# Graph attention layer: TensorE aggregates first in each pair of edge tiles, then transposes and masks, then scores

## The chip, the core and the metric

The kernel runs on one core of a Trainium2 chip. A core has five engines with instruction queues of their own: TensorE (PE), VectorE (DVE), ScalarE (ACT), GpSimd (POOL) and SyncE (SP, which here only starts transfers). They meet through semaphores. The metric is device microseconds (us) of one execution. PE's clock has two levels, and the profile gives the granted one as a share of full speed.

## The reference, cut to what matters

A node array x (3125 x 256) is normalised and goes through three graph layers over 50000 edges, and then through a mixture of experts. Nearly all the time of the graph part is in the edges. Each edge attends between the 4 heads of its source node and the 4 heads of its target node, and the messages are summed by source node:

```python
Q, K, V = ...                                   # nodes x 4 heads x 64, from hidden
scores = einsum('ehd,egd->ehg', Q[src], K[tgt]) / sqrt(64)
attn = softmax(scores, axis=-1)                 # 4 x 4 for each edge
msg = einsum('ehg,egd->ehd', attn, V[tgt]).reshape(-1, 256) + Ee[et]
m = segment_sum(msg @ Wo.T + bo, src)
hidden = relu(layer_norm(hidden + m))
```

## The kernel before, in words

The edges are sorted by windows of 16 source nodes and laid out in tiles of 128 edges. Two tiles are a pair. A layer has 294 pairs, in 24 turns of 12 pairs (`PAIRS`) and one of 6 (`LASTP`). The stage that works on them is `e_phase`, and each engine has its own one, written out by hand; a turn is a loop body. There are three layers, so the stage runs three times, with a node update (`uq_phase`, `uf_phase`) after each.

For a pair, the work is this:

- POOL gathers the key and value rows of 2 x 128 target nodes with two indirect transfers (line 591) into one of 12 places. Before it overwrites a place it waits until the aggregation of the pair that was there is done.
- PE transposes the keys (`key`, line 1606, 4 instructions); ACT copies the result to `kt_s` (`keys`, line 1355).
- PE puts a mask into the bank of the scores (`mask`, line 1610, 2 instructions), then adds queries times keys (`scores`, line 1636, 8 instructions).
- DVE takes the maximum over the window (`best`, line 881), and for each group of four pairs the largest score and the difference from it (`largest`, line 887, and `shifted`, line 891).
- ACT takes the exponential for a group of four pairs (`exps`, line 1370).
- DVE sums, inverts and multiplies for the group (`weights`, lines 896 to 900), and spreads a pair's attention over the window (`spread`, line 910, into `att`).
- PE multiplies `att` with the values (`aggregate`, line 1646, 8 instructions); ACT brings the sums out (`sums_out`, line 1362, into `stage`), and DVE adds them to the window (`add`, line 939).

The engines are skewed against each other by fixed numbers of pairs. In iteration p of a turn PE transposes pair p+1, masks and scores pair p and aggregates pair p-6 (`LAG`). ACT copies keys p, prepares the queries of p+1, and brings out the sums of p-7. On top of that, ACT takes the exponentials of a group at the end of its iterations 1, 5 and 9:

```python
for p in range(pairs):
    keys(p, at)
    ...                                  # queries(p + 1)
    sums_out((p - AL) % PAIRS, ...)
    if p % GP == 1 and (p > 1 or not first):
        exps(GP, ...)
```

DVE does, in step q: `best(q)`; in the steps 0, 4 and 8 `weights` of the group that the exponentials belong to; `spread(q - 4)`; in every fourth step `largest` and `shifted`; and two `add`s of pair q-7. So the pair aggregated in iteration p (p-6) was spread in step p-2, and the first of its group is spread in the steps 0, 4 and 8, right behind `weights`. In step 7 DVE loads the 24 window numbers of the turn into registers (line 929), and ACT does the same in its iteration 11 (lines 1380 to 1382).

PE's waits: `keys_masks` waits for `score_read` (the bank of pair p-3 is read) and for `gathered`; `aggregate` waits for `att_ready` (spread of pair p-6) and `staged` (sums of pair p-8 brought out); `scores` waits for `kT_ready` (the copy of keys p).

Of the kernel before, what the change touches and what calls it, by code (L numbers as in the profile page):

```python
# [49 lines left out]
PAIRS = TILES // 2  # L50
# [3 lines left out]
LAG = 6  # L54
# [34 lines left out]
def build(nc, A, out):  # L89
    ctx = ExitStack()  # L90
    with ctx:
# [1414 lines left out]
        def _(pe):  # L1506
# [84 lines left out]
            def update(l, n, ring):  # L1591
                dst, at = u_bank(l, n), l * NT + n + 1
                if n == 0:
                    pe.wait_ge(S.score_read, 4 + (l + 1) * EP)
                pe.wait_ge(S.u_turned, 2 * at)
                if n >= ring:
                    pe.wait_ge(S.hT_ready, (l + 1) * NT + n - ring + 1)
                for c in range(KC):
                    mm(dst[:, 0:D], aggT[:, n % RA, c, :], wo[:, c, :], start=(c == 0), stop=False, skip_group_check=True)  # L1599
                mm(dst[:, 0:D], cntT[:, n, :], eewo[:, :], start=False, stop=True, skip_group_check=True).then_inc(S.u_done, 1)  # L1600

            def e_phase(l):
                def key(p, u, c):
                    t = 2 * p + u
                    o = u * D + c * P
                    return pe.transpose(bank[3 + p % 2][:, o:o + P], kv[:, t // UB, t % UB, c * P:(c + 1) * P], ident[:, :])  # L1606

                def mask(p, u):
                    m = 2 * (p % 4) + u
                    mm(bank[p % 3][:, u * D:(u + 1) * D], oh[:, p // 4, 1, :],  # L1610
                       maskc[:, m:m + 1, :].to_broadcast([P, H, DH]),
                       start=(u == 0), stop=False, skip_group_check=True)

                def keys_masks(k, landed, p, at, here):
                    if p is not None:
                        pe.wait_ge(S.score_read, at[p + 1])
                        if p % 4 == 0:
                            pe.wait_ge(oh_landed[p // 4], here[p // 4 // 2])
                    for u in range(2):
                        if k is not None:  # L1620
                            pe.wait_ge(gathered[2 * k + u], landed)
                        for c in range(KC):
                            if k is not None:
                                ins = key(k, u, c)
                            if u == 0 and p is not None:
                                mask(p, c)
                    if k is not None:
                        ins.then_inc(S.kT_done, 1)

                def scores(p, at):  # L1630
                    bk = bank[p % 3]
                    pe.wait_ge(S.kT_ready, at[p])
                    for u in range(2):
                        for c in range(KC):
                            o = u * D + c * P
                            ins = mm(bk[:, o:o + P], kt_s[:, p % 2, u, c, :], qbd[:, p % 4, u, :],  # L1636
                                     start=False, stop=(c == KC - 1), skip_group_check=True)
                    ins.then_inc(S.score_done, 1)

                def aggregate(p, ready):  # L1640
                    pe.wait_ge(S.att_ready, ready)
                    pe.wait_ge(S.staged, ready)
                    for t in (2 * p, 2 * p + 1):
                        b, u, o = t // UB, t % UB, t % 2 * P
                        for g in range(0, H, 2):
                            ins = mm(bank[6 + p % 2][:, o:o + P], kv[:, b, u, D + g * DH:D + (g + 2) * DH],  # L1646
                                     att[:, b % 2, u, :, g:g + 2, :].rearrange("p s g h -> p g s h"),
                                     start=(g == 0), stop=(g == H - 2), skip_group_check=True)
                    ins.then_inc(S.agg_done, 1)

                def turn(i, first, last):
                    pairs = LASTP if last else PAIRS
                    at = [pe.snap(l * EP + i * PAIRS + p + 1) for p in range(pairs + 1)]
                    here = [pe.snap((l * (NTURN - h) + i + 1) * 16) for h in range(2)]
                    ahead = pe.snap((l * NTURN + i + 2) * 16)
                    for p in range(pairs):
                        if p + 1 < pairs:
                            keys_masks(p + 1, here[(p + 1) * 2 // PAIRS], p, at, here)
                        elif not last:
                            keys_masks(0, ahead, p, at, here)  # L1660
                        else:
                            keys_masks(None, None, p, at, here)
                        if p >= LAG or not first:
                            aggregate((p - LAG) % PAIRS, at[p])
                        scores(p, at)

                keys_masks(0, pe.snap((l * NTURN + 1) * 16), None, None, None)
                turn(0, True, False)
                with nc.tensor.Fori(1, NTURN - 1) as i:
                    turn(i, False, False)  # L1670
                turn(NTURN - 1, False, True)
                for p in range(LAG):
                    aggregate((LASTP - LAG + p) % PAIRS, pe.snap(l * EP + EP + p + 1))
                    if p == 0:
                        for n in range(EARLY):
                            update(l, n, 3 if l == L - 1 else 4)
# [291 lines left out]
```

## Time and profile before

| | |
|---|---|
| three runs, median (lowest to highest) | 3551.34 us (3551.07 to 3551.55) |
| the profiled execution's own time | 3552.97 us |
| its span, first to last instruction | 3551.2 us |
| mean granted clock of PE | 0.981 |
| instructions | 90047 |

The span is read in stages. The three edge stages lie at about 480 to 1230, 1355 to 2095 and 2220 to 2970 us; ahead of them is the sorting, between them the node updates, and behind them the experts. In the views, PE's busy time is modelled: one matmul of 128 columns is listed with some 275 ns, while the next one begins after about 0.11 us, so starts are the better measure.

### The profile page before, as it was taken

The numbers are of one execution on the slowest core, as the hardware profiler recorded it, in microseconds if no ns is written. First come the engines' busy times: TensorE is split into PE (matmuls) and PEld (weight loads), VectorE is DVE, ScalarE is ACT, GpSimd is POOL, SyncE is SP. The second block draws the span as 40 slices with busy tenths as digits, with TensorE's granted clock in tenths as the row PEclk, the third lists the DMA queues.
The fourth block names the chain that finished last, engine by engine and source line by source line (L and its number), as shares of the span: only waits on it lengthen the run. The fifth ranks groups of instructions, "written<-read, shape, count | busy, mean of one in ns | idle before, by whom it ended". The sixth has DMA issues, their size and how long they took to land.

```text
span 3551.2 us, 90047 instructions
## 1 busy us (share of the span) xinstructions
PE 3347.6 (94%) x26410; PEld 2995.3 (84%) x26411; DVE 2494.7 (70%) x7437; ACT 2590.8 (73%) x7998; POOL 2314.4 (65%) x2522
## 2 busy tenths in 40 slices
PE   7998889999999998999999999999999998779998
PEld 3444669999999957999999976899999997679998
DVE  9999557788787865777878875678787778821111
ACT  3777668888888757888888866788888884434443
POOL 3666047777777765777777775777777776534443
PEclk9999989999999999999999999999999999889999
DMA  2000367777777537777777744777777775356664
GB/s 83 1 1 1 108 234 216 213 215 216 216 216 217 170 113 218 216 216 217 215 215 216 216 140 139 215 216 216 216 216 216 217 215 182 120 185 180 184 186 113
DMA packets 263953, 630.83 MB, mean 178 GB/s; under 512 B 55135, under 2 KB 127766, under 8 KB 255511
## 3 DMA queue, kind: packets, MB, share of 16 engines
q0 software_dynamic: 160416, 477.58, 47.6%
q1 hardware_dynamic: 103431, 152.05, 12.8%
q8 instruction: 41, 0.67, 0.1%
q14 instruction: 65, 0.53, 0.0%
HBM read 577.53 MB, written 52.03 MB: 177 GB/s over the span
## 4 chain that ended last, share of the span: by engine, by line
PE 74%; DVE 16%; issue 5%; DMA 2%; ACT 2%; DVEq 1%; POOL 0%; ACTq 0%; SPq 0%; POOLq 0%
PE bank L1646 19%; PE bank L1636 18%; PE bank L1606 8%; PE bank L1839 6%; PE bank L1851 5%; PE bank L1610 4%; PE bank L1582 4%; DVE arena L783 2%; PE bank L1599 2%; DVE att L910 2%; PE bank L1576 2%; DVE arena L772 2%; DVE sc L881 2%; DVE arena L762 1%; PE bank L1532 1%
## 5 line engine op out<-in xcount | busy, mean ns | idle before, releaser
L591 POOL DMA_INDIRECT arena<-kv_d,gidx x1764 | 1671.1, 947 | 724.8 <-issue 653.9
L1646 PE MATMUL bank<-att,arena 128*128 128x128 f32 x7056 | 945.9, 277 | 39.7 <-DVE att L910 36.0
L1636 PE MATMUL bank<-qbd,kt_s 128*128 128x128 f32 x7056 | 936.0, 276 | 0.0
L1646 PEld LDWEIGHTS bank<-att,arena 128*128 128x128 f32 x7056 | 858.7, 192 | 62.6 <-DVE att L910 55.0
L1636 PEld LDWEIGHTS bank<-qbd,kt_s 128*128 128x128 f32 x7056 | 862.7, 193 | 0.0
L881 DVE TENSOR_REDUCE sc<-bank 128x32 f32<-128x512 f32 x882 | 606.9, 688 | 231.5 <-PE bank L1636 228.6
L1606 PE MATMUL bank<-ident,arena 128*128 128x128 f32 x3528 | 729.6, 275 | 18.8 <-DMA arena<-kv_d,gidx 17.7
L1355 ACT ACTIVATE kt_s<-bank 128x512 f32<-128x512 f32 x882 | 526.5, 597 | 162.6 <-PE bank L1606 148.0
L910 DVE TENSOR_TENSOR att<-bank,oh 128x512 f32<-128x512 f32 x882 | 602.8, 684 | 27.6 <-PE bank L1646 1.6
L939 DVE TENSOR_TENSOR arena<-stage,arena 128x64 f32 x1764 | 405.4, 230 | 195.7 <-DVE arena L939 111.3
L1606 PEld LDWEIGHTS bank<-ident,arena 128*128 128x128 f32 x3528 | 472.5, 142 | 48.9 <-DMA arena<-kv_d,gidx 18.3
L1362 ACT ACTIVATE stage<-bank 64x128 f32<-64x128 f32 x1764 | 478.5, 271 | 37.4 <-PE bank L1646 10.3
L1350 ACT ACTIVATE qbd<-arena 64x64 f32 x1764 | 441.6, 250 | 87.3 <-issue 76.9
L1351 ACT ACTIVATE qbd<-arena 64x64 f32 x1764 | 449.4, 255 | 20.5
L1610 PE MATMUL bank<-maskc,oh 128*128 128x256 bf16 x1764 | 435.1, 274 | 0.0
L573 POOL DMA_INDIRECT rec_d<-arena x211 | 203.9, 966 | 152.2 <-DVE arena L800 94.0
L1270 DVE TENSOR_TENSOR arena<-bank,arena 128x256 f32<-128x256 f32 x56 | 23.8, 425 | 356.4 <-PE bank L1851 356.4
L1290 ACT ACTIVATE arena<-arena 128x592 bf16<-128x592 f32 x180 | 125.6, 775 | 127.8 <-DVE arena L803 127.8
L675 POOL DMA_INDIRECT out<-arena,row_at x56 | 90.8, 1622 | 188.0 <-DVE arena L1274 185.0
L1839 PE MATMUL bank<-xT,arena 128*128 128x128 f32 x1792 | 211.0, 276 | 0.0
L1839 PEld LDWEIGHTS bank<-xT,arena 128*128 128x128 f32 x1792 | 206.3, 193 | 0.2 <-ACT xT L1487 0.2
L1479 ACT ACTIVATE arena<-bank,arena 128x128 f32<-128x128 f32 x448 | 121.6, 384 | 113.5 <-PE bank L1839 113.3
(245 smaller groups left out, 4153.7 us busy)
## 6 DMA issues: line engine op xcount, KB each, us to landing
arena<-in_pack SPq DMA_DIRECT2D x56, 1030.0 KB, 5.3
arena<-kv_d,gidx POOLq DMA_INDIRECT x1764, 3.7
oh<-oh_d SPq DMA_DIRECT2D x219, 64.0 KB
kv_d<-arena SPq DMA_DIRECT2D x50, 256.0 KB, 2.0
xin<-hid_d SPq DMA_DIRECT2D x75, 128.0 KB, 2.2
arena<-in_w SPq DMA_DIRECT2D x8, 1024.0 KB, 8.7
kv_d<-arena SPq DMA_DIRECT2D x5, 1280.0 KB, 5.7
hid_d<-arena SPq DMA_DIRECT2D x50, 128.0 KB, 2.0
```

Of the source, the lines that this page charges most:

```text
L591: pool.indirect_dma_start(kv[:, t // UB, t % UB, :], None, kv_d, bass.IndirectOffsetOnAxis(gidx[:, h, t - h * HT:t - h * HT + 1], 0),).the ...
L881: dve.tensor_reduce(sc[:, 2 * m:2 * m + 2], bank[q % 3][:, :].rearrange("p (t g s h) -> p t g h s", t=2, g=H, s=W), AX.X, ALU.max).then_in ...
L910: dve.tensor_tensor(att[:, b, u:u + 2].rearrange("p t s g h -> p t s (g h)"), at_s[:, 2 * m:2 * m + 2].rearrange("p t g h -> p t (g h)").u ...
L1350: act.activation(qbd[0:DH, p % 4, u, 0:64], q, ACT.Copy)
L1351: act.activation(qbd[DH:P, p % 4, u, 64:128], q, ACT.Copy)
L1355: act.activation(kt_s[:, p % 2], bank[3 + p % 2][:, :].rearrange("p (u c n) -> p u c n", u=2, n=P), ACT.Copy).then_inc(S.kT_ready, 1)
L1362: ins = act.activation(stage[r * DH:(r + 1) * DH, p % 3].rearrange("p u (h s) -> p u h s", h=H), bank[6 + p % 2][r * DH:(r + 1) * DH, 0:2 ...
L1606: return pe.transpose(bank[3 + p % 2][:, o:o + P], kv[:, t // UB, t % UB, c * P:(c + 1) * P], ident[:, :])
L1610: mm(bank[p % 3][:, u * D:(u + 1) * D], oh[:, p // 4, 1, :], maskc[:, m:m + 1, :].to_broadcast([P, H, DH]), start=(u == 0), stop=False, sk ...
L1636: ins = mm(bk[:, o:o + P], kt_s[:, p % 2, u, c, :], qbd[:, p % 4, u, :], start=False, stop=(c == KC - 1), skip_group_check=True)
L1646: ins = mm(bank[6 + p % 2][:, o:o + P], kv[:, b, u, D + g * DH:D + (g + 2) * DH], att[:, b % 2, u, :, g:g + 2, :].rearrange("p s g h -> p ...
L1839: ins = mm(bank[1 + 2 * (p % 2) + h // 4][:, (h % 4) * P:(h % 4 + 1) * P], w1s[:, p, c * HID + h * P:c * HID + (h + 1) * P], xT[:, p % 2, ...
```

## The change

The three steps of an iteration of PE in the edge stage change places. The same instructions with the same waits are issued.

```diff
                     for p in range(pairs):
+                        if p >= LAG or not first:
+                            aggregate((p - LAG) % PAIRS, at[p])
                         if p + 1 < pairs:
                             keys_masks(p + 1, here[(p + 1) * 2 // PAIRS], p, at, here)
                         elif not last:
                             keys_masks(0, ahead, p, at, here)
                         else:
                             keys_masks(None, None, p, at, here)
-                        if p >= LAG or not first:
-                            aggregate((p - LAG) % PAIRS, at[p])
                         scores(p, at)
```

The orders of the other engines, the buffers and the semaphores are unchanged.

## Rows read from the trace of the kernel before

**Rows 1.** The page's first part: busy us, share of the span, instructions.

```profile
PE 3347.6 (94%) x26410; PEld 2995.3 (84%) x26411; DVE 2494.7 (70%) x7437; ACT 2590.8 (73%) x7998; POOL 2314.4 (65%) x2522
```

**Rows 2.** Windows, one stretch: length, busy us of PE, PEld, DVE, ACT, POOL, clock, DMA.

```profile
700.00:800.00 100.00, 98.70 (x880) 96.67 (x879) 80.17 (x212) 86.36 (x298) 75.62 (x81) 1.00 0.74 215
```

**Rows 3.** Waits of PE, whole span: us in total, times, longest.

```profile
PE bank L1646 <- DVE att L910: 36.0, 76, 2.9
...
PE bank L1606 <- DMA arena<-kv_d,gidx: 17.7, 19, 3.2
```

**Rows 4.** Timeline of PE, iterations 4 to 6 of a turn: start, length, instruction.

```profile
985.99 0.27 PE L1606 MATMUL bank<-ident,arena 128*128 128x128 f32 x1
...
986.65 1.06 PE L1646 MATMUL bank<-att,arena 128*128 128x128 f32 x8
987.54 1.06 PE L1636 MATMUL bank<-qbd,kt_s 128*128 128x128 f32 x8
988.43 0.27 PE L1606 MATMUL bank<-ident,arena 128*128 128x128 f32 x1
...
991.53 1.06 PE L1646 MATMUL bank<-att,arena 128*128 128x128 f32 x8
```

**Rows 5.** Timeline of ACT in the same turn, exponentials and copy 5.

```profile
979.35 0.31 ACT L1370 ACTIVATE ex<-sx 128x128 f32<-128x128 f32 x1
...
986.85 0.60 ACT L1355 ACTIVATE kt_s<-bank 128x512 f32<-128x512 f32 x1 [0.34 <-PE bank L1606]
...
988.98 0.31 ACT L1370 ACTIVATE ex<-sx 128x128 f32<-128x128 f32 x1
```

**Rows 6.** Timeline of DVE in the same turn, steps 0 and 4.

```profile
979.69 0.38 DVE L896 TENSOR_REDUCE sm<-ex 128x32 f32<-128x128 f32 x1 [0.19 <-ACT ex L1370]
...
988.70 0.69 DVE L881 TENSOR_REDUCE sc<-bank 128x32 f32<-128x512 f32 x1 [0.41 <-PE bank L1636]
989.32 0.38 DVE L896 TENSOR_REDUCE sm<-ex 128x32 f32<-128x128 f32 x1
...
990.54 0.69 DVE L910 TENSOR_TENSOR att<-bank,oh 128x512 f32<-128x512 f32 x1
```

**Rows 7.** Timeline of PE, iteration 10 of the same turn.

```profile
1000.64 0.27 PE L1606 MATMUL bank<-ident,arena 128*128 128x128 f32 x1
...
1001.78 1.16 PE L1646 MATMUL bank<-att,arena 128*128 128x128 f32 x8 [0.32 <-DVE att L910]
1002.77 1.06 PE L1636 MATMUL bank<-qbd,kt_s 128*128 128x128 f32 x8
```

**Rows 8.** Timeline of ACT, iteration 11 and the next copy.

```profile
1001.57 0.60 ACT L1355 ACTIVATE kt_s<-bank 128x512 f32<-128x512 f32 x1
...
1004.27 0.56 ACT L1362 ACTIVATE stage<-bank 64x128 f32<-64x128 f32 x2
...
1005.09 0.60 ACT L1355 ACTIVATE kt_s<-bank 128x512 f32<-128x512 f32 x1
```

**Rows 9.** Timeline of DVE, from step 7 to the spread of step 8.

```profile
995.96 0.69 DVE L881 TENSOR_REDUCE sc<-bank 128x32 f32<-128x512 f32 x1 [0.63 <-PE bank L1636]
...
1001.03 0.69 DVE L910 TENSOR_TENSOR att<-bank,oh 128x512 f32<-128x512 f32 x1
```

**Rows 10.** Timeline of PE, three of its longer waits for `att`.

```profile
520.40 1.16 PE L1646 MATMUL bank<-att,arena 128*128 128x128 f32 x8 [1.81 <-DVE att L910]
...
1231.45 1.16 PE L1646 MATMUL bank<-att,arena 128*128 128x128 f32 x8 [1.05 <-DVE att L910]
...
1376.60 1.16 PE L1646 MATMUL bank<-att,arena 128*128 128x128 f32 x8 [2.00 <-DVE att L910]
```

**Rows 11.** Windows of PE: length, busy us, granted clock, DMA share, GB/s.

```profile
521.40:525.50 4.10, 4.10 (x25) 0.58 0.43 120
...
1376.60:1382.00 5.40, 5.40 (x48) 1.00 0.70 206
```

**Rows 12.** Timeline of POOL, two gathers in a row.

```profile
999.82 0.95 POOL L591 DMA_INDIRECT arena<-kv_d,gidx  x1 [0.30 <-issue]
...
1001.07 0.95 POOL L591 DMA_INDIRECT arena<-kv_d,gidx  x1 [0.30 <-issue]
```

## The prediction

> **What bounds the kernel now.** I read the page's engine shares first, then the windows of the edge stage, then the list of PE's waits, and then the timelines of PE, ACT and DVE over one turn side by side. The shares name PE [rows 1]. The windows confirm it where the change is: in 100 us of the edge stage PE is busy for 98.70 us at the full clock, ACT for 86.36 and DVE for 80.17 [rows 2]. The list of waits shows how little PE stands still in the whole span: 36.0 us for `att` in 76 times, and 17.7 us for gathers in 19 [rows 3]. The PE timeline gives the pace: transposes and masks take 0.66 us (985.99 to 986.65), the aggregation 0.89, the scores 0.89, together 2.44 a pair [rows 4]. A turn of 12 pairs would be 29.3 us without a wait.
>
> POOL is close behind. Its gathers start 1.25 us apart [rows 12], so the 24 of a turn take 30.0 us. The turn as it stands is about 29.9 (29.3 and a wait of 0.6, below). So there is nearly nothing to win on PE: POOL would hold the pace a little above that.
>
> **The change part by part.** Nothing is added or removed, and no transfer is issued by PE. In each iteration the aggregation (0.89) moves ahead of the transposes and masks (0.66). PE's own work stays 2.44 us a pair. The scores stay where they were in the iteration, since both steps ahead of them still are. Two things shift against them: `aggregate` wants its `att` 0.66 us earlier, and the transposes, and with them all that ACT does behind the copy of the keys, come 0.89 us later. Both pull at the same chain, because the exponentials stand behind a copy of keys in ACT's order: copy 4k+1 (its transposes are in PE's iteration 4k), queries, sums, exponentials, then on DVE `weights` and `spread`, then PE's aggregation in iteration 4k+2.
>
> The chain's length, from the first transpose of iteration 4: to the copy on ACT 0.86 (985.99 to 986.85) [rows 4, 5]; copy to exponentials 2.13 (986.85 to 988.98) [rows 5]; exponentials to the sum on DVE 0.34 (979.35 to 979.69, where DVE was waiting for them) [rows 5, 6]; sum to the end of the spread 1.91 (989.32 to 990.54, plus 0.69) [rows 6]; end of the spread to the aggregation 0.06 (1001.72 to 1001.78) [rows 7, 9]. Together 5.30 us. Before, the aggregation of iteration 6 stands two iterations and 0.66 behind that transpose, 5.54 us (985.99 to 991.53) [rows 4]. So the chain had 0.24 us to spare, and that alone is why this wait is hidden now.
>
> After the change I count from the start of the aggregation. The transposes of iteration 4 start 0.89 in, the chain ends at 0.89 + 5.30 = 6.19, and the aggregation of iteration 6 is due at 2 x 2.44 = 4.88. It waits 1.31 us. A wait also costs a slow restart: behind one, the scores start 0.99 after the aggregation and not 0.89 (1001.78 to 1002.77) [rows 7], so 0.10 more. Waiting on PE stops everything queued behind it, transposes, scores and so the copies and maxima of the next pairs, so nothing is caught up while it lasts, and the next group of four pairs meets the same chain. From the aggregation of iteration 2 to that of 6 it is 2.54 + 2.44 + 6.19 = 11.17 us in place of 9.76: 1.41 more.
>
> Iteration 10 has a second chain, through DVE's loading of its window numbers: the maximum of step 7 starts 2.64 us into iteration 7 (995.96 against 1000.64 less 3 x 2.44) and the spread of step 8 ends 5.76 after it [rows 7, 9]. With the 0.06 that is 8.46 from the start of iteration 7, so 2.54 + 8.46 = 11.00 from the aggregation of iteration 6. The chain through ACT gives 11.17 again and ends last. 1.41 more.
>
> From iteration 10 to iteration 2 of the next turn ACT is in arrears. Its copy 11 starts 0.99 + 0.86 = 1.85 after the aggregation of iteration 10; iteration 11 takes it 3.52 (1001.57 to 1005.09, with its register loads) [rows 8]; iteration 0 takes 2.13. So copy 1 starts at 7.50, later than its transposes allow (near 6.9). Then 2.13, 0.34, 1.91 and 0.06 follow: the aggregation of iteration 2 starts at 11.94 in place of 9.76, 2.18 more. A part of it falls on iteration 0, whose `staged` comes at 1.85 + 3.26 (1004.27 and 0.56 against 1001.57) + 0.06 = 5.17 while it is due at 4.98 [rows 8]; some 1.8 fall on iteration 2.
>
> What hides where it costs nothing: the scores still find their keys (copied by 2.5 us into the iteration before, wanted at 2.44 + 1.55), the masks wait for a maximum of three pairs back, and the gathers' condition, an aggregation done, comes earlier in an iteration; with a longer turn POOL's 30.0 us are no longer close.
>
> Sum of a turn: 1.41 + 1.41 + 2.18 = 5.00. Before, the turn shown loses 0.48 at iteration 10 (1001.78 against 1000.64 + 0.66) and 0.10 for the restart, 0.6 [rows 7]. Net 4.4 us. Each of the three places occurs 24 times a layer, 72 in all: 72 x 4.4 = 317. The first group of a layer has no wait of iteration 2 ahead of it, so 3 x 1.41 fall away: 313 us.
>
> At this place the weight loads matter a little. The restart of 0.10 is what the rows show after a wait [rows 7]. The Trainium skill (TensorE: Matmul & The Clock Gate, section "Architectural detail: the array is 16x 32x32, not 1x 128x128") says that TensorE's queue can pull weight loads ahead of matmuls in flight. If that reached across the new waits, 216 x 0.10 = 22 us would fall away from the sum; I go by the row.
>
> **The clock.** PE's waits grow to a length at which its clock sometimes fell. Behind a wait of 1.81 us the clock's mean was 0.58 over the next stretch of 4.10 us; behind one of 2.00 it stayed at 1.00, and a wait of 1.05 stands among full-speed work [rows 10, 11]. One fall costs about 4.10 x 0.42 = 1.7 us, and all of it is on the chain, since the next four iterations of PE are. The waits of iterations 6 and 10 will be listed with about 1.15 us (1.31 less the 0.16 that the modelled end of the matmul before covers: 0.48 was listed as 0.32), which is near the wait that had no fall; those of iteration 2 with about 1.6, between none in one and one in two. Bounds: no fall, 0, and a fall at all 216, 367 us. I take a third of the 72 of iteration 2: 24 x 1.7 = 41 us.
>
> Against the profiled execution's own 3552.97 us (span 3551.2) this gives 3552.97 + 313 + 41 = 3907; against the median of the runs, 1.6 below it, 3905.
>
> **The rivals.**
>
> Vector, not Scalar, sets the time of `att`. Then the later copies don't count, and only the lost cover does. For it speaks that in step 4 the sum on DVE started right behind the maximum (988.70, then 989.32), without waiting for the exponentials [rows 6]. Against it: the exponentials had started just 0.34 before that sum, so there was nothing to spare. Its price: iteration 6 gets `att` at 2.71 + 0.62 + 1.91 + 0.06 = 5.30 against 4.88, 0.42; iteration 10, 8.46 - 7.32 = 1.14; iteration 2 by the same cover about 0.8. With three restarts 2.7 a turn, net 2.1, times 72: 151, so 3702 us.
>
> The clock falls at every new wait. Then 313 + 367, so 4231 us. For it speaks the fall behind the 1.81 us wait, against it the wait of 2.00 without one [rows 10, 11]. The Trainium skill has a rule to this effect (same page, section "A second HAM failure mode: psum-queue depth-cycling"): a TensorE that idles briefly but often between groups of matmuls was seen to swing between its two clocks. By that rule this rival holds; the traced wait of 2.00 us disagrees with it as a rule for each wait.
>
> Nothing changes, 3551 us. That holds if the chain had more than 0.89 + 0.66 = 1.55 us to spare at all three places. The timelines show 0.24 at one [rows 4, 6] and a wait already at another [rows 7].
>
> It gets faster. An aggregation that is issued earlier in its iteration frees its place in the value buffer 0.66 us sooner, POOL gathers sooner, and the 17.7 us that PE waits for gathers go [rows 3]. It decides only where the spare time above is over 1.55 us, and POOL's 30.0 us a turn then stop it there: 3551 - 18 = 3533 us.
>
> **How the numbers follow.** The chain through ACT: 0.81. Vector sets it: 0.06. The clock at every wait: 0.06. No change: 0.04. Faster: 0.03. The likeliest gives 3905. Its range: below, the arrears of ACT at the turn's end are hidden (0.77 x 72 = 55) and no clock falls (41), so 3809, and 9 for the durations, 3800; above, a third of all 216 waits bring a fall (72 x 1.7 = 122 in place of 41), 3986, and 0.16 us more at each of the 216 places, 4020. That holds about 8 in 10 of all. A measurement of this kernel tells 0.2% from no change. Slower by more: 0.81 + 0.06 + 0.06 = 0.93; within: 0.04; faster: 0.03.
>
> **What would show it.** In the profile after: PE's waits for `att` rise from 36.0 us in 76 times to about 72 x (1.15 + 1.15 + 1.6) = 280 us in some 216; the sum on DVE (line 896) waits for the exponentials three times in a turn for near 0.9 us; POOL waits for PE's aggregations; a turn takes 34.3 us; PE is busy for some 87 us of 100 in the edge stage. If the waits stand only at iteration 10, or are near 0.4 at iteration 6, Vector sets the time. If the clock of these stretches is well under 1.00, the clock's share was too small here. If the turn is still 30 us, the chain wasn't as tight as read.

## The result and the profile after

The changed kernel takes 3859.25 us (median of 8 runs, 3856.32 to 3861.55) against 3551.05 (8 runs) for the kernel before. The ratio is 1.0868 with a 95% interval of 1.0856 to 1.0880, so 308 us slower. The forecast was 3905 with a range of 3800 to 4020. The profiled execution took 3857.47 us, with a span of 3855.7.

The page's first line of the changed kernel shows the same instructions on every engine with busy times within 1.5% of before, and that PE's share has fallen from 94% to 88% [rows 1]. (PE's listed time rises a little, since the modelled ends of matmuls run into the waits.) The stretch from 700 to 800 us has 88.11 us of PE where it had 98.70 [rows 2]; the columns are those of that row.

```profile
PE 3397.4 (88%) x26410; PEld 3014.3 (78%) x26411; DVE 2514.8 (65%) x7437; ACT 2590.1 (67%) x7998; POOL 2314.3 (60%) x2522
```

```profile
700.00:800.00 100.00, 88.11 (x770) 85.28 (x770) 70.83 (x183) 74.78 (x258) 65.98 (x71) 1.00 0.66 189
```

PE's waits of the changed kernel, whole span: the wait for `att` has grown from 36.0 us in 76 times to 288.8 in 220, three in a turn, and the wait for `staged`, at iteration 0, is new in number (66 times, 5 before). The wait for gathers has shrunk by 4 us [rows 3].

```profile
PE bank L1646 <- DVE att L910: 288.8, 220, 6.2
...
PE bank L1606 <- DMA arena<-kv_d,gidx: 13.8, 13, 3.2
PE bank L1646 <- ACT stage L1362: 13.6, 66, 1.1
```

DVE's waits of the changed kernel, whole span, show who is behind it: the sum of the softmax now waits for ACT's exponentials, twice in a turn.

```profile
DVE sm L896 <- ACT ex L1370: 152.7, 145, 1.5
```

One turn on PE in the changed kernel, the aggregations that waited: iterations 2, 6, 10, then 0 and 2 of the next turn.

```profile
979.00 1.16 PE L1646 MATMUL bank<-att,arena 128*128 128x128 f32 x8 [1.57 <-DVE att L910]
...
990.18 1.16 PE L1646 MATMUL bank<-att,arena 128*128 128x128 f32 x8 [1.14 <-DVE att L910]
...
1001.35 1.16 PE L1646 MATMUL bank<-att,arena 128*128 128x128 f32 x8 [1.14 <-DVE att L910]
...
1006.67 1.13 PE L1646 MATMUL bank<-att,arena 128*128 128x128 f32 x8 [0.17 <-ACT stage L1362]
...
1013.35 1.16 PE L1646 MATMUL bank<-att,arena 128*128 128x128 f32 x8 [1.56 <-DVE att L910]
```

From 979.00 to 1013.35 a turn is 34.35 us. Before it was 29.99: the aggregation of iteration 10 started at 1001.78 [rows 7] and one turn earlier at 971.79:

```profile
971.79 1.16 PE L1646 MATMUL bank<-att,arena 128*128 128x128 f32 x8 [0.32 <-DVE att L910]
```

72 x 4.36 is 314 us, so the steady turns hold the whole loss. From PE's first transpose to its last aggregation, the three edge stages grew from 761, 752 and 753 us to 862, 855 and 855, together by 306 us, against 304.5 us of the span.

The chain itself, read from iteration 4 to iteration 6 of that turn. PE's aggregation of iteration 4 and its first transpose:

```profile
983.99 1.06 PE L1646 MATMUL bank<-att,arena 128*128 128x128 f32 x8
984.88 0.27 PE L1606 MATMUL bank<-ident,arena 128*128 128x128 f32 x1
```

ACT's copy 5, which waits for those transposes, and the exponentials behind it:

```profile
985.74 0.60 ACT L1355 ACTIVATE kt_s<-bank 128x512 f32<-128x512 f32 x1 [0.34 <-PE bank L1606]
...
987.87 0.31 ACT L1370 ACTIVATE ex<-sx 128x128 f32<-128x128 f32 x1
```

DVE's step 4, the maximum, the sum and the spread:

```profile
986.70 0.69 DVE L881 TENSOR_REDUCE sc<-bank 128x32 f32<-128x512 f32 x1 [0.42 <-PE bank L1636]
988.21 0.38 DVE L896 TENSOR_REDUCE sm<-ex 128x32 f32<-128x128 f32 x1 [0.81 <-ACT ex L1370]
...
989.43 0.69 DVE L910 TENSOR_TENSOR att<-bank,oh 128x512 f32<-128x512 f32 x1
```

The transpose starts 0.89 after the aggregation, the copy 0.86 after that, the exponentials 2.13 later, the sum 0.34, the end of the spread 1.91 (989.43 + 0.69 = 990.12), the aggregation of iteration 6 0.06 later, at 990.18. That is 6.19 us, with every link as long as before [rows 4, 5, 6, 7, 9]. Before, DVE's sum came right behind its maximum [rows 6]; now DVE stands idle for 0.81 us ahead of it.

At iteration 10 the sum still comes right behind its maximum, and the exponentials (999.04) start 0.34 ahead of it, so there the two chains end almost together:

```profile
998.63 0.69 DVE L881 TENSOR_REDUCE sc<-bank 128x32 f32<-128x512 f32 x1
999.38 0.38 DVE L896 TENSOR_REDUCE sm<-ex 128x32 f32<-128x128 f32 x1
```

### The profile page after: what moved, and what is told of

The parts are those of the page before. It is cut to its first block, busy times and chain, and to the rows that moved or that the text cites. A ratio compares the mean times of both kernels' runs of the same rounds, so it can differ in the third digit from the quotient of the medians.

```text
span 3855.7 us, 90047 instructions
## 1 busy us (share of the span) xinstructions
PE 3397.4 (88%) x26410; PEld 3014.3 (78%) x26411; DVE 2514.8 (65%) x7437; ACT 2590.1 (67%) x7998; POOL 2314.3 (60%) x2522
## 4 chain that ended last, share of the span: by engine, by line
PE 50%; DVE 20%; ACT 13%; issue 11%; ACTq 4%; DMA 1%; DVEq 1%; POOL 0%; SPq 0%; POOLq 0%
PE bank L1646 13%; PE bank L1636 7%; PE bank L1606 6%; PE bank L1839 5%; PE bank L1851 5%; DVE att L910 4%; ACT stage L1362 4%; PE bank L1582 3%; ACT qbd L1350 3%; PE bank L1610 3%; ACTq L1381 3%; ACT qbd L1351 3%; DVE sm L896 2%; DVE rc L898 2%; DVE arena L783 2%
## 5 line engine op out<-in xcount | busy, mean ns | idle before, releaser
L1646 PE MATMUL bank<-att,arena 128*128 128x128 f32 x7056 | 960.8, 279 | 303.7 <-DVE att L910 288.8
L1851 PE MATMUL bank<-arena 128*128 x896 | 202.6, 379 | 0.0
```

## The experiments

All are compared with the kernel before, run on the same chips, whose median was 3550.9 us beside four of the runs (exponentials early, transposes first, one pair more of lag, the aggregation the other way) and 3550.36 beside the other four.

**Exponentials early.** The changed kernel, with one call on ACT moved:

```diff
                         keys(p, at)
+                        if p % GP == 1 and (p > 1 or not first):
+                            exps(GP, act.snap(l * EG + i * GT + p // GP))
                         if p + 1 < pairs:
                             queries(p + 1)
...
-                        if p % GP == 1 and (p > 1 or not first):
-                            exps(GP, act.snap(l * EG + i * GT + p // GP))
```

> The changed kernel with ScalarE's exponentials moved, within their iteration, from behind the queries and sums to right behind the copy of the keys. Theory (the chain copy 4k+1, queries, sums, exponentials, spread, aggregation sets the time): the exponentials come 1.63 us earlier, VectorE's maximum of step 4 is then the later end, the wait of iteration 6 falls from 1.31 to about 0.4 us, that of iteration 10 to about 1.1 (VectorE's register loads), that of iteration 2 to about 0.3; about 2.5 us a turn and 72 turns come back: near 3680 us. Rival (only the position of the aggregation counts, VectorE sets the time): no gain, 3850 to 3870 us.

3683.0 us, ratio 1.0377 (1.0360 to 1.0394). 176 us came back without a touch on PE or DVE. The waits that are left over stand where VectorE's place sets them, in one turn of this run at iterations 6, 10 and 2 (forecast before the listing's 0.16: 0.4, 1.1 and 0.3):

```profile
1706.58 1.16 PE L1646 MATMUL bank<-att,arena 128*128 128x128 f32 x8 [0.23 <-DVE att L910]
...
1717.59 1.16 PE L1646 MATMUL bank<-att,arena 128*128 128x128 f32 x8 [0.98 <-DVE att L910]
...
1728.18 1.16 PE L1646 MATMUL bank<-att,arena 128*128 128x128 f32 x8 [0.17 <-DVE att L910]
```

Ahead of the first of them DVE's sum follows its maximum, and the maximum waits for the scores:

```profile
1704.02 0.69 DVE L881 TENSOR_REDUCE sc<-bank 128x32 f32<-128x512 f32 x1 [0.42 <-PE bank L1636]
1704.63 0.37 DVE L896 TENSOR_REDUCE sm<-ex 128x32 f32<-128x128 f32 x1
```

So in the changed order some 176 us hang on where the exponentials stand in ACT's queue. The remaining 132 us are there with the exponentials out of the way, since the aggregation has lost its cover, the transposes and masks that used to run ahead of it; PE's wait for `staged` stays as well, 14.4 us in 69 times. The rival by which VectorE alone sets the time was wrong as the cause of the whole, and right for most of the remainder.

**Transposes first.** In place of the interleaved `keys_masks`, two functions, and this order:

```diff
                     for p in range(pairs):
-                        if p >= LAG or not first:
-                            aggregate((p - LAG) % PAIRS, at[p])
                         if p + 1 < pairs:
-                            keys_masks(p + 1, here[(p + 1) * 2 // PAIRS], p, at, here)
+                            transposes(p + 1, here[(p + 1) * 2 // PAIRS])
                         elif not last:
-                            keys_masks(0, ahead, p, at, here)
-                        else:
-                            keys_masks(None, None, p, at, here)
+                            transposes(0, ahead)
+                        if p >= LAG or not first:
+                            aggregate((p - LAG) % PAIRS, at[p])
+                        masks(p, at, here)
                         scores(p, at)
```

> Order in an iteration: 4 transposes, aggregation, 2 masks, scores. The aggregation loses the 0.22 us of the two masks as cover, but the transposes end 0.22 us earlier, so the chain through ScalarE keeps its spare time. Theory: only iteration 10 (VectorE's chain) waits some 0.2 us more, 72 times: 3555 to 3570 us. Rival (the cover ahead of the aggregation counts, a third of it is lost): a third of the loss, near 3655 us.

3569.6 us, ratio 1.0054 (1.0037 to 1.0070), 19 us slower than before: at the upper end of what the chain gives (3555 to 3570), 85 us from the rival. In this run's turn the wait of iteration 10 is the only one listed, 0.54 where it was 0.32 [rows 7], 0.22 more as the two masks are worth:

```profile
1725.77 1.16 PE L1644 MATMUL bank<-att,arena 128*128 128x128 f32 x8 [0.54 <-DVE att L910]
```

**Masks first.** The same two functions with masks, aggregation, transposes, scores.

> Order in an iteration: 2 masks, aggregation, 4 transposes, scores. The aggregation gets 0.22 us of cover back, and the transposes start 0.22 us later but are not interleaved with masks, so the copy comes when it came in the changed kernel. Theory: each of the three waits of a turn is 0.22 us shorter than in the changed kernel, 216 x 0.22 = 47 us: near 3812 us. Rival (the cover counts alone): a third of the loss comes back, near 3757 us.

3812.85 us, ratio 1.0735 (1.0717 to 1.0753). The chain's 3812 is met. The waits of one turn of this run were 0.93, 1.56 and 0.94 us at iterations 10, 2 and 6, where the changed kernel has 1.14, 1.56 and 1.14. So those of iterations 6 and 10 are some 0.2 shorter, as forecast, and that of iteration 2 is not. At the turn's end it is 11.78 us from iteration 10 to iteration 2 (1710.79 to 1722.57) where it was 12.00, and the 0.22 has come off the wait of iteration 0, which is no longer listed.

```profile
1710.79 1.16 PE L1644 MATMUL bank<-att,arena 128*128 128x128 f32 x8 [0.93 <-DVE att L910]
...
1722.57 1.16 PE L1644 MATMUL bank<-att,arena 128*128 128x128 f32 x8 [1.56 <-DVE att L910]
...
1733.54 1.16 PE L1644 MATMUL bank<-att,arena 128*128 128x128 f32 x8 [0.94 <-DVE att L910]
```

Together the two runs say which half of the edit costs: with the transposes at the head, 19 us; with them behind the aggregation, 262 us. The aggregation has lost cover in both, 0.22 us in the first and 0.44 in the second, but even 0.44 and the restart of 0.10 at each of 216 places would be only 117 us.

**One pair more of lag.** The changed kernel with one constant different:

```diff
-LAG = 6
+LAG = 7
```

> The changed kernel with the aggregation one pair further behind (LAG 7 in place of 6, and the additions with it). Theory (a latency chain, nothing else): the aggregation has 2.44 us more, which is more than each of the three waits of a turn (1.3, 1.3, 1.8), so the loss goes altogether: 3540 to 3560 us, at the pace of the gathers (30.0 us a turn). Rival (the order as such costs, through restarts or PE's own work): stays above 3800 us.

3552.32 us, ratio 1.0006 (0.9996 to 1.0015). The whole loss is gone with the changed order kept, so the order as such costs nothing that shows at the pace of the gathers, 30.0 us a turn. The exponentials are still late in this run. DVE's sum waits for them as in the changed kernel (152.7 us there), but PE no longer sees it:

```profile
DVE sm L896 <- ACT ex L1370: 136.4, 211, 1.5
```

**Exponentials late.** The changed kernel with the call on ACT in iterations 2, 6 and 10 (and at the end of the last turn, where there is no such iteration):

```diff
-                        if p % GP == 1 and (p > 1 or not first):
+                        if (p % GP == 2 and (p > 2 or not first)) or (last and p == LASTP - 1):
                             exps(GP, act.snap(l * EG + i * GT + p // GP))
```

> The changed kernel with ScalarE's exponentials one iteration later (end of iterations 2, 6 and 10 in place of 1, 5 and 9), which doubles the suspected wait. Theory (latency chain): the chain grows by 2.44 us where ScalarE is on time and by 2.13 where it is in arrears, 7.0 us a turn, 72 turns: 505 us more, near 4365 us if TensorE's clock stays up behind waits of some 3.6 and 3.9 us; each fall of the clock would add about 1.7 us, 367 us if it falls behind all 216, near 4730. Rival (VectorE's place sets the time, ScalarE has room): little more than the 3859 us of the change.

4575.47 us, ratio 1.2885 (1.2864 to 1.2907), 716 us above the change. The chain accounts for 505. The other 211 are the clock, between the bounds given. One window over much of the first edge stage of this run (the columns are those of [rows 2]); the other two stages have 0.92 as well:

```profile
600.00:1450.00 850.00, 640.70 (x5081) 618.59 (x5080) 465.51 (x1208) 500.48 (x1713) 438.22 (x462) 0.92 0.52 146
```

Three waits in a row, at iterations 2, 6 and 10, show that not each brings a fall and what one costs. Behind the first the eight matmuls take 2.08 us, behind the next two 1.16.

```profile
1746.44 2.08 PE L1646 MATMUL bank<-att,arena 128*128 128x128 f32 x8 [3.59 <-DVE att L910]
...
1761.46 1.16 PE L1646 MATMUL bank<-att,arena 128*128 128x128 f32 x8 [3.58 <-DVE att L910]
...
1775.07 1.16 PE L1646 MATMUL bank<-att,arena 128*128 128x128 f32 x8 [3.58 <-DVE att L910]
```

From the second to the third it is 13.61 us, just the chain's 11.17 + 2.44; from the first to the second, with the fall, 15.02, so 1.41 more. In the next turn the clock falls behind the waits of iterations 2 and 6, and from the one (1789.22) to the other (1804.46) it is 15.24, 1.63 more. Two such falls in each of 72 turns would be 219 us, against the 211 that the chain leaves over.

**The aggregation the other way.** The kernel before, with scores ahead of the aggregation:

```diff
                             keys_masks(None, None, p, at, here)
-                        if p >= LAG or not first:
-                            aggregate((p - LAG) % PAIRS, at[p])
                         scores(p, at)
+                        if p >= LAG or not first:
+                            aggregate((p - LAG) % PAIRS, at[p])
```

> The kernel before with the aggregation moved the other way: transposes and masks, scores, aggregation. Theory: the aggregation is due 0.89 us later, so the wait of 0.6 us a turn that was left goes, but GpSimd's 24 gathers of 1.25 us take 30.0 us a turn and hold the pace: 3540 to 3555 us. Rival (TensorE alone sets the pace): 72 turns of 29.3 us in place of 29.95, near 3505 us.

3547.9 us, ratio 0.9994 (0.9984 to 1.0003): no difference. PE's matmuls have hardly a listed wait left in this run and yet its turn is no shorter. The reason shows in their starts. In about every second iteration the last two transposes begin 0.16 to 0.27 us after the instruction ahead of them, as here 0.26 (1702.64 against 1702.38), in place of 0.11. That is a wait of up to 0.16 us, which the modelled length of 0.27 covers. The list of the weight loads' waits has it, and names the gather: 68.6 us in 221 times, where the kernel before has 18.3 in 18.

```profile
1702.38 0.27 PE L1610 MATMUL bank<-maskc,oh 128*128 128x256 bf16 x1
1702.64 0.44 PE L1606 MATMUL bank<-ident,arena 128*128 128x128 f32 x2
```

```profile
PEld bank L1606 <- DMA arena<-kv_d,gidx: 68.6, 221, 3.2
```

**Two gathers less in a turn**, in that order and in the order of the kernel before. These two kernels leave out work that the result needs, so their times tell of the pace alone:

```diff
                         for t in (2 * p, 2 * p + 1):
+                            if p == PAIRS - 1:
+                                pool.sem_inc(gathered[t], 16)
+                                continue
                             pool.indirect_dma_start(
```

> Transposes and masks, scores, aggregation (as in the order of the run e4), with the two gathers of the last pair of each full turn left out, so that pair works on what lay in its place before; everything else runs as always. Theory (GpSimd's 24 gathers of 1.25 us hold that order at 30.0 us a turn): with 22 they take 27.5, TensorE's own 29.3 hold it, 72 x 0.65 = 47 us less than e4: near 3503 us. Rival (TensorE's own work is 30 us in that order): no change, 3540 to 3555 us.

3499.2 us, ratio 0.9854 (0.9838 to 0.9871), 49 us less than with all gathers. A turn takes 29.3 us, PE's own work, and PE is never listed idle in this window:

```profile
1700.00:1800.00 100.00, 100.00 (x903) 99.09 (x902) 80.56 (x214) 89.09 (x308) 71.88 (x77) 1.00 0.72 205
```

> The kernel before with the same two gathers of each full turn left out. Theory: its turn holds 29.3 us of TensorE's work and 0.6 of waits for the attention weights, which stay, and the gathers were only just beside it: 3535 to 3552 us. Rival (the gathers set the pace of the kernel before too): the turn falls to 29.3, near 3505 us.

3548.09 us, ratio 0.9994 (0.9984 to 1.0004). So in the kernel before two limits stand side by side, PE's work with its 0.7 us of waits and restarts (29.99 a turn) and POOL's 24 gathers (30.0), and neither gives anything if it is moved alone. Both together give 49 us, shown here with gathers left out. Of the kernels that do the whole work none was faster than the one before.

## Why the prediction was right, and where it was wrong

*What bounds the kernel.* Right. PE's order alone had nothing to win; the run with scores ahead of the aggregation and the two with fewer gathers show POOL's pace just behind PE's.

*The chain and its spare time of 0.24 us.* Right, link by link: 6.19 us forecast, 6.19 read. Moving the exponentials ahead in ACT's queue, moving them back and giving the aggregation one pair more each changed the time as the chain says: by -176 (forecast -180), by +716 (forecast +505, and up to 367 more by the clock), and by -307 (forecast to between 3540 and 3560 us; 3552). One reading was too kind: the prediction has a wait at iteration 10 alone in a turn of the kernel before, but iteration 2 had nothing to spare there either. Its aggregation at 981.66 shows no wait, but the restart, as the scores start 1.00 later:

```profile
981.66 1.16 PE L1646 MATMUL bank<-att,arena 128*128 128x128 f32 x8
982.66 1.06 PE L1636 MATMUL bank<-qbd,kt_s 128*128 128x128 f32 x8
```

*The three places of a turn.* Forecast 11.17, 11.17 and 11.94 us between the aggregations; read 11.18 (979.00 to 990.18), 11.17 and 12.00. Listed waits forecast 1.6, 1.15 and 1.15; read 1.57, 1.14 and 1.14. The wait of iteration 0 for `staged` is there but was put too low: forecast 0.19 late, it came 0.34 late (1006.67 against 1003.89 and 2.44), of which 0.17 is listed. The sign named for DVE was wrong in part: its sum was to wait for the exponentials three times in a turn for near 0.9 us, and it waits twice, for 1.31 and 0.81. At iteration 10 the prediction's own two chains were only 0.17 apart (11.17 and 11.00), too little for such a wait. POOL's wait for PE's aggregations, a sign too, rose from 67.9 us to 332.1.

*The sum of 313 us.* 308 by the medians, 305 by the spans. The turn before was 29.99 and not 29.88, by the restart of iteration 2, and the turn after 34.35 and not 34.28, so these two slips nearly cancel; 4 us of waits for gathers are given back.

*The clock: the step that failed, by its size.* The prediction let the clock fall behind a third of the 72 waits of iteration 2 and added 41 us for it. It measured near nothing: the windows of the three steady stretches of the changed kernel have a clock of 1.00, and its mean over the whole execution is 0.981, as before.

```profile
700.00:1300.00 600.00, 528.99 (x4606) 511.42 (x4606) 424.30 (x1100) 452.88 (x1558) 397.05 (x420) 1.00 0.66 189
1500.00:2250.00 750.00, 663.14 (x5775) 641.25 (x5775) 531.46 (x1377) 564.31 (x1940) 496.95 (x525) 1.00 0.66 189
2480.00:3200.00 720.00, 636.26 (x5541) 615.15 (x5539) 508.42 (x1320) 542.68 (x1865) 476.37 (x502) 1.00 0.66 188
```

This term is nearly all of the 46 us between 3905 and 3859. The price of one fall, 1.7 us, was near what the run with late exponentials shows (1.41 and 1.63); their number, 24, was wrong. The one fall behind 1.81 us from which it was taken [rows 10, 11] came early in the first edge stage, 15 us after a longer wait of the kernel before, behind which the eight matmuls took 2.08 us:

```profile
505.75 2.08 PE L1646 MATMUL bank<-att,arena 128*128 128x128 f32 x8 [2.88 <-DVE att L910]
```

It was no measure for the waits of a steady turn. Why the clock fell there, and not behind the wait of 2.00 us, no run here shows.

*The rule on brief idling.* The Trainium skill (TensorE: Matmul & The Clock Gate, section "A second HAM failure mode: psum-queue depth-cycling") tells of a kernel whose TensorE idled briefly and often between groups of matmuls and swung between its clocks. Here 216 waits of 1.1 to 1.6 us, one for every four pairs, left it at 1.00; with waits of about 3.6 us at the same places it swung, at a mean of 0.92.

*The restart.* The 0.10 us behind a wait is there at the new ones (the next step starts 1.00 after the aggregation at 1001.35, and 0.89 after one that didn't wait). The weight load of the waiting aggregation, of values that had been gathered long before, was not taken ahead of the wait: it is listed at 990.18, with its matmul, behind an idle time of its own.

```profile
990.18 0.97 PEld L1646 LDWEIGHTS bank<-att,arena 128*128 128x128 f32 x8 [1.33 <-DVE att L910]
```

*The rivals.* VectorE's place sets most of what is left once the exponentials are early, 132 us (the rival's price was 151), not the time of the change. The clock at every wait, no change, and a gain did not come.

## What to carry to other kernels

Where several in-order engines pass a group of work around, look for work that stands in an engine's queue behind something it doesn't need: here the exponentials stood behind a copy of keys of a later pair, so a step moved on TensorE delayed the softmax through ScalarE. Add up such a chain from starts in the timelines, subtract it from the time the skew allows (here 5.54 less 5.30 us), and an edit that moves either end by more than the difference costs the excess at each round, however idle the engines on it look. Here one more step of skew gave the whole loss back, and the call moved ahead in its queue gave back 176 of 308 us.

## What the runs showed of the hardware that was not expected

A matmul engine at 99.9% listed busy time (99.88 us of 1700 to 1800) can still be waiting: in the run with scores ahead of the aggregation, waits of up to 0.16 us for gathers vanish under the modelled 0.27 us of a matmul, and the pace a pair was 2.5 us in place of 2.44; the starts and the waits of the weight loads tell. And PE's clock took some 216 idle gaps of 1.1 to 1.6 us in the edge stages without a fall in the steady turns, but fell behind some, not all, of the gaps of 3.6 us.
